# Three edits to a fused nine-layer network: LSTM loop in 32-column tiles, query bias folded ahead of the head loop, delta prologue reordered

### What does this kernel compute?

```python
def _L1_attn_ref(h, W_qkvb, W_o, ln_g, ln_b):          # delta-rule attention, 8 heads of 64
    qkvb = jnp.einsum('lbd,ed->lbe', h, W_qkvb).reshape(slen, bsz, N_HEAD, 3 * D_HEAD + 1)
    q, k, v, beta = jnp.split(qkvb, [D_HEAD, 2 * D_HEAD, 3 * D_HEAD], axis=-1)
    beta = jax.nn.sigmoid(beta); q = _dpfp(q); k = _dpfp(k)   # relu, two rolled products, normalised
    ...
    def step(W, inp):
        v_old = jnp.einsum('bhd,bhde->bhe', kt, W)
        W = W + jnp.einsum('bhd,bhe->bhde', kt, bt * (vt - v_old))
        return (W, jnp.einsum('bhd,bhde->bhe', qt, W))
...
def _L1_ffn_ref(x, router_w, router_b, Wi, Wh, b, Wo, bo):    # 8 LSTM experts, 2 picks, 64 steps here
    def step(carry, xt):
        gates = xt @ Wi + h @ Wh + b
        i_, f_, g_, o_ = jnp.split(gates, 4, axis=-1)
        c = jax.nn.sigmoid(f_) * c + jax.nn.sigmoid(i_) * jnp.tanh(g_)
        h = jax.nn.sigmoid(o_) * jnp.tanh(c)
        return ((h, c), h @ Wo + bo)
...
def _L3_ffn_ref(x, ...):                                # 8 groups of 16 query heads, compressed keys
    q = (xn @ Wq_w + Wq_b).reshape(b, s, G, H, DQK)
    kv = xn @ Wkv_w + Wkv_b
    ...
    kc = jnp.einsum('bsd,bsl->bld', k, w).reshape(b, L, G, DQK)
    qk = jnp.einsum('bsghd,blgd->bghsl', q, kc) * (1.0 / DQK ** 0.5)
```

### What was edited?

In the LSTM loop the bias product (before: one product with 12 rows of contraction, 128 output columns) becomes four products of 32 output columns, with its operands padded by zeros to 128 rows; the transpose of the hidden state becomes four float32 products with the identity, 32 columns each; the pick product is cut in the same way. The gates are laid out in another order (forget, input, candidate, output), and ScalarE reads them in three operations, with a semaphore each, where it read them in two. In the grouped attention the product of the query bias and the keys is formed in the compression stage for all 128 heads at once (weights times bias first, then one product a token tile), and two of the eight rounds of each group's preparation go away. In the delta layer the key and query projections of head 0 come first, betas and values after them, with the values read by ScalarE from other PSUM banks; the projections of head 1 come ahead of head 0's gram products; and the solve waits for the lists it uses next, where it waited for all four.

```diff
@@ lstm_experts, ScalarE @@
-                    a(sig[:, g, :], psG[:, 2 * parity + g, 0:3 * P], ACT.Sigmoid)
-                    a(cand[:, g, :], psG[:, 2 * parity + g, 3 * P:GATES], ACT.Tanh).then_inc(gates_read[g], 1)
+                    a(sig[:, g, :], psG[:, 2 * parity + g, 0:2 * P], ACT.Sigmoid).then_inc(forget[g], 1)
+                    a(cand[:, g, :], psG[:, 2 * parity + g, 2 * P:3 * P], ACT.Tanh).then_inc(cand_in[g], 1)
+                    a(outg[:, g, :], psG[:, 2 * parity + g, 3 * P:GATES], ACT.Sigmoid).then_inc(gates_read[g], 1)
@@ lstm_experts, VectorE @@
-                    dve.wait_ge(gates_read[g], t + 1)
-                    v.tensor_tensor(ig[:, g, :], sig[:, g, 0:P], cand[:, g, :], ALU.mult)
-                    v.tensor_tensor(cell[:, g, :], sig[:, g, P:2 * P], cell[:, g, :], ALU.mult
-                                    ).then_inc(cell_in[g], 1)
+                    dve.wait_ge(forget[g], t + 1)
+                    v.tensor_tensor(cell[:, g, :], sig[:, g, 0:P], cell[:, g, :], ALU.mult)
+                    dve.wait_ge(cand_in[g], t + 1)
+                    v.tensor_tensor(ig[:, g, :], sig[:, g, P:2 * P], cand[:, g, :], ALU.mult).then_inc(cell_in[g], 1)
@@ lstm_experts, TensorE @@
-                mm(psG[:, bank, :], member[:, :], b3[:, g * GATES:(g + 1) * GATES], start=True, stop=False)
+                for j in range(MEMBERS):
+                    rows = slice(j * TRACK_ROWS, (j + 1) * TRACK_ROWS)
+                    mm(psG[rows, bank, :], member[:, rows], b3[:, g * GATES:(g + 1) * GATES], start=True, stop=False)
...
-                    tr(psH[:, g, 0:P], hrow[:, g, :], c.ident[:, :]).then_inc(h_ps[g], 1)
+                    for j in range(MEMBERS):
+                        dims = slice(j * TRACK_ROWS, (j + 1) * TRACK_ROWS)
+                        ins = mm(psH[dims, g, 0:P], hrow[:, g, dims], c.ident[:, :], start=True, stop=True)
+                    ins.then_inc(h_ps[g], 1)
...
-                    ins = mm(psP[:, parity, g * MEMBERS * PLACES:(g + 1) * MEMBERS * PLACES], hrow[:, g, :],
-                             pick[:, parity, g, :], start=True, stop=True)
+                    for j in range(MEMBERS):
+                        dims = slice(j * TRACK_ROWS, (j + 1) * TRACK_ROWS)
+                        ins = mm(psP[dims, parity, g * MEMBERS * PLACES:(g + 1) * MEMBERS * PLACES],
+                                 hrow[:, g, dims], pick[:, parity, g, :], start=True, stop=True)
@@ delta_attention, VectorE @@
-            for j in range(PAIRS):
-                dve.wait_ge(s["vps"], j + 1)
-                v.tensor_copy(V[:, j, :, :].rearrange("p h d -> p (h d)"), psY[:, j % 2, :]).then_inc(s["v"], 1)
...
-            prepare(work)
+            for d in range(ZUNITS):
+                rolled(0, d)
+            for d in range(ZUNITS // 2):
+                rolled(1, d)
+            for part in range(3):
+                lists_part(0, part)
+            for d in range(ZUNITS // 2, ZUNITS):
+                rolled(1, d)
@@ delta_attention, TensorE (prepare: project 0, gram 0, project 1, after betas and values) @@
-            prepare(work)
+            pe.wait_ge(s["kq"], 16)
+            for u in range(YUNITS):
+                project(0, u)
+            for j in range(PAIRS):
+                ins = mm(gs[:, j * DHEADS:(j + 1) * DHEADS], xt[:, j * P:(j + 1) * P], w("beta"),
+                         start=True, stop=True)
+            ins.then_inc(s["bps"], 1)
+            for j in range(PAIRS):
+                if j >= 2 * CHAINS:
+                    pe.wait_ge(s["v"], j - 2 * CHAINS + 1)
+                mm(psM[:, j % (2 * CHAINS), :], xt[:, j * P:(j + 1) * P], w("v"), start=True, stop=True
+                   ).then_inc(s["vps"], 1)
+            for u in range(YUNITS):
+                project(1, u)
+            for j in range(PAIRS):
+                gram(0, j)
+            pe.wait_ge(s["v"], PAIRS)
             for h in range(DHEADS):
-                pe.wait_ge(s["lists"], 4 * h + 4)
                 for k, (group, by) in enumerate(DSTEPS):
+                    if group[0] in LISTED:
+                        pe.wait_ge(s["lists"], 4 * h + LISTED[group[0]])
@@ compress @@
+            for g in range(GROUPS8):
+                heads_of = slice(P + g * GHEADS, P + (g + 1) * GHEADS)
+                bq = w("bq")[:, g * GHEADS:(g + 1) * GHEADS]
+                mm(psM[:, 0, heads_of], w("wk")[:, g * P:(g + 1) * P], bq, start=True, stop=True)
+                ins = mm(psM[:, 1, heads_of], w("bk")[:, g:g + 1].broadcast_to([P, P]), bq, start=True, stop=True)
             ins.then_inc(s["mps"], 1)
...
+            pe.wait_ge(s["kbq"], 1)
+            for i in range(TILES):
+                ins = mm(psM[:, i // 4, i % 4 * P:(i % 4 + 1) * P], XT[:, i * P:(i + 1) * P], kbq[:, :],
+                         start=True, stop=True)
+            ins.then_inc(s["bqkps"], 1)
...
+            dve.wait_ge(s["bqkps"], 1)
+            v.tensor_tensor(bqk[:, :, :], psM[:, :, :].rearrange("p a (i n) -> p (a i) n", n=P),
+                            kbq_b[:, :].unsqueeze(1).broadcast_to([P, TILES, P]), ALU.add)
@@ heads @@
-    PREP = 8
+    PREP = 6
...
-                        if r < 6:
-                            for par in range(2):
-                                ins = mm(bank[:, j * GHEADS:(j + 1) * GHEADS], keys[:, par, i * P:(i + 1) * P],
-                                         g(gg, "bq"), start=par == 0, stop=par == 1)
-                        else:
-                            ins = tr(bank[:, j * P:(j + 1) * P], VT[:, gg, i * P:(i + 1) * P], c.ident[:, :])
+                        ins = tr(bank[:, j * P:(j + 1) * P], VT[:, gg, i * P:(i + 1) * P], c.ident[:, :])
```

More of the change, by code:

```diff
@@ L1197, in gates @@
         parts = a.reshape(*a.shape[:-1], 4, P)
-        return parts[..., [0, 1, 3, 2], :].reshape(a.shape)
+        return parts[..., [1, 0, 2, 3], :].reshape(a.shape)
     t = np.arange(P)
@@ L1258, in lstm_experts @@
                  "bdve",
[L1259 removed]
+                 "bothps", "bothT", "spread", "rps", "coefR", "idb", "padded", "split", "moved", "memb", "zero", "xm", "pick",
                  "pickps", "hsel", "out", "ord")
         s = {k: c.sem("lstm_" + k) for k in names}
[L1262 removed]
+        gates_ps, forget, cand_in, gates_read, cell_in, cell_new, cell_tanh, h_row, h_T, h_ps = (
             [c.sem(f"lstm_{k}{g}") for g in range(GROUPS)]
[L1264 removed]
+            for k in ("gates", "forget", "cand", "gates_read", "cell_in", "cell_new", "cell_tanh", "h_row", "h_T",
+                      "h_ps"))
         block = st.enter_context(nc.Block())
@@ L1760, in _ @@
                 t(lst["far"][:, :, 1:], ga[:, :, :], each("far", 1), ALU.mult).then_inc(s["lists"], 1)
+                pool.wait_ge(s["lists"], 4 * h + 1)
+                t(lst["D1"], lst["At0"], each("eye"), ALU.add).then_inc(s["lists"], 1)
+                if h == 0:
+                    pool.wait_ge(s["v"], PAIRS)
                 t(lst["rhs"], V[:, :, h, :], sumk[:, h % 2, :].unsqueeze(2).broadcast_to([P, PAIRS, DDIM]),
                   ALU.mult).then_inc(s["lists"], 1)
-                pool.wait_ge(s["lists"], 4 * h + 1)
-                t(lst["D1"], lst["At0"], each("eye"), ALU.add).then_inc(s["lists"], 1)
             n2.power(pool)
@@ L1786, in _ @@
             work = (nothing, nothing, project, nothing)
-            prepare(work)
+            for u in range(YUNITS):
+                project(0, u)
+            act.wait_ge(s["bps"], 1)
+            a(beta[:, :, :], psGS[:, 0, 0:PAIRS * DHEADS].rearrange("p (j h) -> p j h", h=DHEADS), ACT.Sigmoid
+              ).then_inc(s["beta"], 1)
+            for j in range(PAIRS):
+                act.wait_ge(s["vps"], j + 1)
+                a(V[:, j, :, :].rearrange("p h d -> p (h d)"), psM[:, j % (2 * CHAINS), :], ACT.Copy
+                  ).then_inc(s["v"], 1)
+            for u in range(YUNITS):
+                project(1, u)
             for h in range(DHEADS):
@@ L1909, in _ @@
             pe.wait_ge(s["xT"], 2)
[L1910 to L1917, removed]
             def project(h, u):
                 n, kq, half = unit(h, u)
-                if n < 2:
-                    pe.wait_ge(s["v"], PAIRS)
-                else:
+                if n >= 2:
                     pe.wait_ge(s["y0"], n - 1)
@@ L2285, in __init__ @@
                 self.out_tile, self.out_group = (col - 2) % TILES, (col - 2) // TILES % 2
-                self.base = PREP if self.first else 8 * col + 4 + PREP * (col // TILES)
+                self.base = PREP if self.first else 8 * col + PREP - 4 + PREP * (col // TILES)
                 if known and v == UNITS:
@@ L2434, in body @@
                                     psA[:, :].rearrange("p (h t) -> p h t", t=PLACES),
-                                    bqk[:, t.tile, :].unsqueeze(2).broadcast_to([P, GHEADS, PLACES]), ALU.add
+                                    bqk[:, t.tile, bass.ds((t.it * 2 + t.col // TILES) * GHEADS, GHEADS)]
```

(1 more changed line is left out.)

54 lines of the change are left out of this document (25 added, 29 removed).

### What did one profiled run look like?

One profiled execution on the slowest core, in us unless ns is written; L12 is line 12 of the kernel. 1 busy time (PEld: TensorE's weight loads), 2 busy tenths in 40 slices (PEclk: granted clock), 3 DMA queues, 4 the chain that ended last, 5 costly groups with the idle time before them and its releaser, 6 DMA issues. The chain is left out here.

```text
span 2575.4 us, 47676 instructions
## 1 busy us (share of the span) xinstructions
PE 2259.2 (88%) x20052; PEld 1495.1 (58%) x20052; DVE 1343.4 (52%) x2391; ACT 890.2 (35%) x1717; POOL 451.8 (18%) x331
## 2 busy tenths in 40 slices
PE   6628748999699999877589999999999999999994
PEld 1213326888333333444477777777777777777773
DVE  7769653444555555265445444544544455454553
ACT  0034002223234333204344444444444444444441
POOL 0020131111011111012222111221211212121110
PEclk9969878999599999878799999999999999999997
DMA  9700012220200000000300100000000000100000
GB/s 393 312 8 0 20 63 84 74 74 8 85 0 0 0 0 0 15 9 18 127 1 1 52 2 20 34 20 34 1 19 34 20 34 1 39 14 1 1 1 9
DMA packets 16381, 104.91 MB, mean 41 GB/s; under 512 B 2628, under 2 KB 3652, under 8 KB 8512
## 3 DMA queue, kind: packets, MB, share of 16 engines
q1 hardware_dynamic: 16200, 102.23, 10.7%
HBM read 84.90 MB, written 0.52 MB: 33 GB/s over the span
## 5 line engine op out<-in xcount | busy, mean ns | idle before, releaser
L2527 PE MATMUL gh_psH<-gh_w,gh_zT 128*128 128x256 f32 x2048 | 521.0, 388 | 3.2 <-DVE gh_zT L2459 2.4
L2527 PEld LDWEIGHTS gh_psH<-gh_w,gh_zT 128*128 128x128 f32 x2048 | 362.4, 192 | 89.4 <-issue 54.2
L2351 POOL TENSOR_TENSOR gh_p<-gh_p,gh_tot 128x1600 f32<-128x1600 f32 x64 | 183.2, 2863 | 985.5 <-DVE gh_tot L2451 985.5
L2408 ACT ACTIVATE gh_pT<-gh_psR 100x512 f32<-100x512 f32 x256 | 146.4, 595 | 401.3 <-PE gh_psR L2586 401.0
L2449 DVE TENSOR_REDUCE gh_tot<-gh_p 128x16 f32<-128x1600 f32 x64 | 116.5, 1820 | 293.4 <-ACT gh_p L2415 293.4
L2544 PE MATMUL gh_psR<-g_xT,gh_qkv 128*128 128x128 f32 x2048 | 248.0, 280 | 11.4 <-ACT gh_qT L2401 6.5
L2544 PEld LDWEIGHTS gh_psR<-g_xT,gh_qkv 128*128 128x128 f32 x2048 | 246.4, 194 | 16.3 <-ACT gh_qT L2401 7.0
L2401 ACT ACTIVATE gh_qT<-gh_psR 128x512 f32<-128x512 f32 x256 | 152.5, 597 | 97.9 <-PE gh_psR L2544 97.9
L2439 DVE TENSOR_REDUCE gh_top<-gh_psS 128x16 f32<-128x1600 f32 x64 | 116.8, 1824 | 123.5 <-PE gh_psS L2568 123.5
L2586 PE MATMUL gh_psR<-ident,gh_p 128*100 128x128 f32 x1024 | 151.1, 281 | 2.4 <-ACT gh_v L2390 1.5
L1492 PE MATMUL lstm_psG<-lstm_w,lstm_xm 128*32 128x512 f32 x1024 | 137.5, 609 | 0.0
(11 more groups left out here) (483 smaller groups left out, 3557.4 us busy)
## 6 DMA issues: line engine op xcount, KB each, us to landing
gene_ring<-in_genes SPq DMA_DIRECT2D x39, 1120.0 KB, 11.9
gh_w<-in_g_w SPq DMA_DIRECT2D x8, 2048.0 KB, 8.3
delta_y_rolled<-delta_y SPq DMA_DIRECT2D x32, 448.0 KB
gh_qkv<-in_g_qkv SPq DMA_DIRECT2D x8, 1169.0 KB, 5.2
lstm_w<-in_lstm SPq DMA_DIRECT2D x1, 4608.0 KB, 14.6
g_pre<-in_g_pre SPq DMA_DIRECT2D x1, 1536.0 KB, 6.2
delta_w<-in_delta SPq DMA_DIRECT2D x1, 1408.0 KB, 7.4
switch_w<-in_switch SPq DMA_DIRECT2D x1, 1240.0 KB, 5.9
```

What stands on the lines that cost most here:

```text
L2351: nc.gpsimd.tensor_tensor(PR[:, b, :, :, :], PR[:, b, :, :, :], tot[:, b, :, :].unsqueeze(3).broadcast_to([P, SPANS, 4, LATENT]), ALU.mult ...
L2408: rounds(t, k, SPANS, lambda r, bank: a(PT[:, r, :, :].rearrange("p a b -> p (a b)"), bank[0:LATENT, :], ACT.Copy))
L2527: ins = mm(psH[:, 0:FF2], zT[:, h, :, :].rearrange("p r t -> p (r t)"), W1[:, t.out_group, h, :], start=h == 0, stop=h == GHEADS - 1)
```

### What were the times without the change?

| | |
|---|---|
| time, median of 3 runs (lowest to highest) | 2576.37 us (2571.57 to 2579.13) |
| profiled execution: its own time, its span | 2577.14 us, 2575.4 us |
| TensorE matmul busy | 2259.2 us, 88% of the span |
| VectorE, ScalarE, GpSimd busy | 1343.4, 890.2, 451.8 us |
| mean granted TensorE clock | 0.927 of full speed |

### What was predicted before the run?

TensorE was taken to set the LSTM loop's pace, and the three edits' terms to add: 28 us LSTM loop, 18 delta prologue, 13 net grouped attention, 59 us in sum, giving 2517 us, range 2494 to 2543.

### Did it help?

New time over old: 0.9839, so faster.

The kernel after takes 2533.62 us (median; 2530.51 to 2538.64) where the kernel before took 2575.72 us beside it (2571.57 to 2579.13). The ratio is 0.9839, with a 95% interval of 0.9817 to 0.9861: 42 us off, where 59 were forecast. The profiled execution took 2534.39 us.

The account below looks back on a forecast made before the run.

Parts of the forecast that it names:

- 28 us from the LSTM loop: LSTM loop: smaller tiles cut each half step from 2.60 to about 2.4 us; 0.22 us over 128 half steps.
- 18 from the delta prologue: Delta layer: projecting first ends TensorE's wait for head 1's rolled products near 384 instead of 402.26.
- 13 from the grouped attention: Grouped attention: 2.7 us less in each of eight preparations, 21 us, minus 8 us given back in the compression stage.
- TensorE sets the pace: LSTM loop: TensorE bounds the half step, 2.60 us from one transpose to the next without a gap.
- should be ready by then: LSTM loop: the hidden state, its gate chain shortened, is ready within the new half step of about 2.4 us.
- the feared 0.11 us for each: LSTM loop, slower case: twenty small tile instructions cost 0.11 us each, 187 us more, about 2730 us; slower had chance 0.04.
- its terms (1.86, 0.22, 0.11 to 0.2, 0.22 to 0.3): LSTM half step in us: input and recurrent products, transpose as tiles, picks, bias; summed to about 2.4.
- the way to a smaller gain: LSTM loop: the gate chain, not TensorE, then sets the half step; no size or separate chance given.
- the wait that was named: Delta prologue: TensorE's wait for head 1's rolled products, ending at 402.26, should end near 384, 18 us earlier.
- The wait for ScalarE's reads: Head-loop preparations: value transposes must wait for ScalarE, so 2.7 us is gained each, not the 3.72 of bias products.
- The terms add, as assumed: Whole kernel: the three edits act in stretches that follow one another, so their gains add to 59 us.
- had been counted (8 us, less the first preparation's 2.7): Compression stage: 32 added products ahead of its transposes, 3.7 us and up to twice that at lower clock; 8 us back.

### Why was the prediction right in direction and range, and 17 us too hopeful?

The forecast was 2517 us, a sum of 28 us from the LSTM loop, 18 from the delta prologue and 13 from the grouped attention. Measured were 2533.62 us, 42 us less than before. The main cause of the gain is that each edit shortened the stage that it touches: 13.0 us in the LSTM loop, 15.3 in the delta layer, 31.5 in seven preparations of the head loop. (A unit of the head loop is one tile of one group; once a group comes a preparation of keys and values. A half step of the LSTM loop is one group's share of a time step, from one transpose of the hidden state to the next; there are 128.) The main cause of what is missing is in the LSTM loop, which gave less than half of its 28 us: VectorE, slowed by GpSimd, delivers the hidden state later than TensorE could take it.

- **LSTM loop: the mis-sized term, 28 us forecast, 13.0 measured.** The step that failed is "TensorE sets the pace", with a half step of about 2.4 us, and the hidden state "should be ready by then". Even in the kernel before it held only in every second half step, the one of 2.60 us that was read; the others took 2.71, with the transpose 0.05 to 0.06 us behind the hidden state. The small tiles were as cheap as forecast, and the feared 0.11 us for each did not come: transposes and picks, sixteen instructions, hold TensorE for 0.36 us in all.

  The sum was loose, too: its terms (1.86, 0.22, 0.11 to 0.2, 0.22 to 0.3) give 2.41 to 2.58 us, so 3 to 24 us over the loop and not 28. TensorE alone came out below it, at 2.29 us where VectorE's operations were put in another order and it ran without a gap, because the input and recurrent products went from 1.86 to about 1.7 us, for a reason that no run shows.

  But the half step is 2.57 us, because VectorE sets it. VectorE works in order through both groups: hidden-state product, wait for the transpose, copy of it, then the other group's three cell operations, wait for the tanh, next hidden-state product. That takes 2.30 us undisturbed, and in alternate half steps GpSimd's making of the masked inputs stretches one VectorE product from 0.28 to as much as 0.77 us. With those masked inputs left out, the half step was 2.35 us; with GpSimd's work kept and one operand of each VectorE product placed in PSUM, it was 2.33 us, and the kernel took 2507.9 us. So the 15 us missing here are the stretch, not the tiles: without it the loop is 41.5 us shorter than before, more than the 28. The chain in VectorE and ScalarE had been named as the way to a smaller gain; its neighbour GpSimd had not been looked at, though the trace of before shows the same product stretched to 0.64 us.
- By the Trainium skill, page "SBUF — State Buffer", section "Who interferes with whom", a VectorE instruction with two SBUF inputs contends with a GpSimd instruction that reads SBUF, and one with at most one SBUF input, outside the two-port modes, does not. By that rule moving one operand to PSUM must end the stretch, and the trace agrees: 128 such products took at most 0.291 us each, with 0.771 before the move.
- **The two parts of the LSTM edit.** With the 128-column products put back, the new gate order alone made the loop 2.3 us shorter, with half steps of 2.63 us in which TensorE stood idle for the hidden state for 2.5 us in all; the tiles gave the other 10.7.
- **Delta prologue: right, 18 forecast, 15.7 measured** at the wait that was named, 15.3 for the layer. Alone this edit made the kernel 2557.91 us, against 2578.49 beside it. What is missing of the 18 us lies just ahead of that wait: the last four rolled products of head 1, which before took 2.50 us, took 6.03, from 380.5 to 386.5 us, while GpSimd makes the solve's lists from 380.1 to 386.0. They too have two operands in SBUF; that this is the same stretch was not shown, since putting an operand elsewhere was not tried.
- **Grouped attention: the net was right by compensation, 13 forecast, 12.7 measured** (17.5 less in the head loop, 4.8 more in the compression). A preparation gave 4.5 us, not 2.7. The wait for ScalarE's reads came as counted (0.78 us), but besides the bias products a fall of the granted clock to 0.53 behind them, close to the lower level of 1.2 GHz, went away. Then 10.9 us came back in two units, by a cause that the forecast lacked: TensorE stands still behind the jump back of the head loop, for 1.92 and 4.43 us where before it stood once for 1.90. Moving the code by 128 instructions, with nothing in the loop changed, brought the two units from 26.7 and 27.0 us to 21.7 and 21.6; issuing a 2 MB weight load one unit later brought them to 24.0. The place of the loop in the program, and the transfer beside it, decide the stall. That it is the fetch of TensorE's instructions is inferred: in twelve such gaps of four kernels TensorE went on 2.3 to 3.2 us after a transfer on the queue that the profile calls instruction began, and in the gap of 4.43 us that transfer began 2.1 us after TensorE's last product had ended, with the 2 MB load under way. The profile names no engine for that queue.
- The Trainium skill, page "Runtime: NRT & Kernel Launch", section "Instruction fetch mechanics", says that instructions come in blocks of 256, and that a taken branch to a target outside the current window must first fetch the target's page. The gaps and what a shift by 128 did to them agree with it.
- **The terms add, as assumed, within the noise.** The three edits alone gave ratios of 0.9974, 0.9921 and 0.9917, whose product would be 48 us, and together 42, with intervals of 3 to 6 us to either side; in the profiled executions 9.8, 15.0 and 18.0 us add up to the 42.8 of the whole. The LSTM edit alone was worth only 0.3%, because 6.8 us of its 13 were lost in the head loop, which it doesn't touch: the two units behind the jump took 25.0 and 24.6 us instead of 21.5 and 21.4.
- **The compression's 4.8 us** had been counted (8 us, less the first preparation's 2.7). It is a matter of order: with the folding moved behind the compression's own products the stage was 4.6 us shorter, and the two head units behind it, which had run at a granted clock of 0.77 instead of 0.94 and lost 3.5 us, gained 3.1 of them back at 0.94.
- **Left open.** The tail took 4.3 us more at a lower granted clock (0.71, before 0.78), and the linear layer 3.2 us less at a higher one (0.81, before 0.73); neither has changed code, and what set these clocks was not tried. The fourth half step of each turn of the LSTM loop stays at 2.45 to 2.48 us even without the stretch: VectorE's first operation starts 0.38 us after the start of the copy instead of 0.21, once a turn. Whether that is the loop's own jump on VectorE was not tried.

A version with those causes removed (operands in PSUM, folding behind, weight load later, code shifted) took 2489.53 us, ratio 0.9662 against the kernel before.

### What carries over to other kernels?

When an edit makes the engine that sets the pace faster, add up the next engine's chain from one turn to the next, in its own order and through both halves of a software pipeline, and look at which neighbour runs beside each of its operations; that sum, not the saved time, bounds the gain. A value that only ScalarE and VectorE pass on can stand in spare PSUM columns, which here was worth more (about 26 us) than the whole tiling of the loop. After any change of instruction count ahead of a loop, compare the passes behind its jump back before putting their time down to the edit.

### What did the runs show of the hardware that was not expected?

- A VectorE product of 128 columns with both operands in SBUF took up to 0.771 us beside a GpSimd operation, and the same product at most 0.291 us with one operand in PSUM.
- Behind 32 products of 16 columns, which kept TensorE busy for 3.60 us of 3.60, the granted clock fell to 0.53; without them it stayed at 1.00 in the same place.
- 128 more TensorE instructions far ahead of a loop made two of its passes 5 us shorter each, and a 2 MB load issued at the jump back, not one pass later, lengthened a stall from 1.39 to 4.43 us.
- Waits of TensorE on a semaphore that already has the value are not free: 256 of them, 128 instructions in the profile, put ahead of the delta layer's first product made that layer 6.6 us longer.
